# A Macaron block on one core: queue order of the first unit's raw weights, finer pair-sum remainders, and three reorderings

**Profile.** How to read it: one execution, slowest core, us unless ns; L and a number is a source line. 1 busy time by engine, 2 the same in 40 slices (tenths; PEclk the granted TensorE clock), 3 DMA queues, 4 the chain that set the end, 5 groups by cost and what they waited for, 6 DMA issues and landing times.

```text
span 981.5 us, 11624 instructions
## 1 busy us (share of the span) xinstructions
PE 897.3 (91%) x4088; PEld 733.0 (75%) x4088; DVE 610.6 (62%) x1054; ACT 316.7 (32%) x518; POOL 360.3 (37%) x681
## 2 busy tenths in 40 slices
PE   3999998778778779999999989999999899999998
PEld 2776986566666568788888877888888778888877
DVE  6788876776466466855555667555566765444452
ACT  3432545532233233423123244122232431222221
POOL 5974466721212123523233354232243442222221
PEclk9999999999889889999999999999999999999999
DMA  8200000054535439546545555556456657666445
GB/s 322 104 1 0 2 1 2 0 215 171 213 131 199 187 142 298 157 154 193 169 137 179 170 163 150 156 177 181 135 167 192 202 152 225 194 195 194 147 129 172
DMA packets 41594, 149.05 MB, mean 152 GB/s; under 512 B 3520, under 2 KB 3776, under 8 KB 40128
## 3 DMA queue, kind: packets, MB, share of 16 engines
q0 software_dynamic: 29040, 100.93, 33.9%
q1 hardware_dynamic: 12496, 47.37, 12.6%
HBM read 118.14 MB, written 30.15 MB: 151 GB/s over the span
## 4 chain that ended last, share of the span: by engine, by line
PE 71%; DVE 11%; DMA 8%; POOL 4%; ACT 3%; issue 2%; SPq 0%; ACTq 0%; POOLq 0%; DVEq 0%
PE front L1353 13%; PE front L1355 13%; PE front L1354 13%; DMA raw_weights<-wgu 7%; PE acc L1307 7%; PE acc L1308 6%; PE acc L1309 6%; DVE hidden_lo L1174 4%; PE front L444 3%; PE acc L1244 2%; PE acc L1243 2%; PE acc L1242 2%; POOL x_rows L713 1%; PE front L1244 1%; PE front L1243 1%
## 5 line engine op out<-in xcount | busy, mean ns | idle before, releaser
L1353 PE MATMUL front<-row_operands_hi,weight_operands 128*128 128x512 f32 x616 | 246.1, 400 | 36.3 <-DVE snapshots L1137 35.1
L1355 PE MATMUL front<-row_operands_hi,weight_operands 128*128 128x512 f32 x616 | 243.8, 396 | 0.0
L1354 PE MATMUL front<-row_operands_lo,weight_operands 128*128 128x512 f32 x616 | 243.3, 395 | 0.0
L1353 PEld LDWEIGHTS front<-row_operands_hi,weight_operands 128*128 128x128 f32 x616 | 117.1, 190 | 65.7 <-DVE snapshots L1137 37.1
L1307 PE MATMUL acc<-down_weights,hidden_hi 128*128 128x512 f32 x352 | 144.9, 412 | 12.4 <-DVE hidden_lo L1174 11.5
L1137 DVE TENSOR_TENSOR snapshots<-front,snapshots 128x512 f32<-128x512 f32 x132 | 91.1, 690 | 93.8 <-PE front L1355 92.3
L1308 PE MATMUL acc<-down_weights,hidden_hi 128*128 128x512 f32 x352 | 140.7, 400 | 0.0
L1309 PE MATMUL acc<-down_weights,hidden_lo 128*128 128x512 f32 x352 | 140.0, 398 | 0.0
L1355 PEld LDWEIGHTS front<-row_operands_hi,weight_operands 128*128 128x128 f32 x616 | 117.6, 191 | 25.1
L1354 PEld LDWEIGHTS front<-row_operands_lo,weight_operands 128*128 128x128 f32 x616 | 117.5, 191 | 23.5
L1137 DVE TENSOR_TENSOR gate_up<-front,snapshots 128x512 f32<-128x512 f32 x88 | 60.8, 691 | 90.2 <-PE front L1355 90.2
(11 more groups left out here) (159 smaller groups left out, 1331.2 us busy)
## 6 DMA issues: line engine op xcount, KB each, us to landing
weight_operands<-saved_weights POOLq DMA_DIRECT2D x33, 1280.0 KB, 6.3
down_weights<-saved_down POOLq DMA_DIRECT2D x77, 512.0 KB, 4.0
saved_weights<-weight_operands SPq DMA_DIRECT2D x11, 1792.0 KB, 8.1
weight_operands<-saved_weights POOLq DMA_DIRECT2D x33, 512.0 KB, 4.2
raw_weights<-wgu SPq DMA_DIRECT2D x11, 512.0 KB, 7.9
saved_down<-down_weights SPq DMA_DIRECT2D x11, 512.0 KB, 4.0
x_rows<-x_in SPq DMA_DIRECT2D x3, 1024.0 KB, 14.0
out<-x_rows SPq DMA_DIRECT2D x3, 1024.0 KB, 5.0
```

The lines of the kernel that those rows point to most:

```text
L1353: T.matmul(o, wh, xh, start=(j == 0), stop=False)
L1354: T.matmul(o, wh, xl, start=False, stop=False)
L1355: last = T.matmul(o, wl, xh, start=False, stop=(j == 1))
```

**Starting point.**

| what | before |
|---|---|
| time, median of 3 runs | 984.4 us (977.99 to 985.14) |
| profiled execution | 983.38 us, span 981.5 us |
| PE busy, span share | 897.3 us, 91% |
| DVE / ACT / POOL busy | 610.6 / 316.7 / 360.3 us |
| chain: PE / DVE / DMA | 71% / 11% / 8% |
| chain: DMA raw_weights<-wgu | 7% |
| raw load, 512 KB x11: issue to landing | 7.9 us |
| split store, 1792 KB x11: issue to landing | 8.1 us |
| down split store 512 KB, raw down load 256 KB | 4.0, 3.1 us |
| busy from 156 to 186 us (prep items): PE, POOL | 20.26, 24.61 us of 30 |

**Task.**

```python
x = x + 0.5 * quant_ffn0(layernorm(x))      # x @ dequantised(512x512).T + bias
x = x + s4_0(layernorm(x))                  # causal convolution along D = 512
x = x + 0.5 * quant_ffn0(layernorm(x))
x = x + 0.5 * ffn1(layernorm(x))
x = x + s4_1(layernorm(x))
x = x + 0.5 * ffn1(layernorm(x))
# ffn1(x) = (silu(x @ W_gate.T) * (x @ W_up.T)) @ W_down.T
```

**Change tried.** The sync engine queues the raw load of step k+2 ahead of the store of split block k+1. VectorE makes the first two weight sums behind the read of M6 in place of ahead of it, and the other two behind the read of M5. POOL makes the low part of a pair's four sums in four instructions, two and two, at two places. It adds the bias one visit ahead. ScalarE does the norms of a unit's last step behind the first pair's copies and sums.

```diff
--- before.py
+++ after.py
@@ -23,7 +23,7 @@
 FT = (F + P - 1) // P
 CONST_COLUMNS = 5
 BLK = 4
-STATS_AHEAD, RSTD_AHEAD, NORM_AHEAD, XT_AHEAD = 7, 6, 5, 4
+STATS_AHEAD, RSTD_AHEAD, NORM_AHEAD, XT_AHEAD, BIAS_AHEAD = 7, 6, 5, 4, 1
 LN_SLOTS = 8
 XT_SLOTS = 4
 EMB_SLOTS = 2
@@ -495,7 +495,7 @@
             dve.wait_ge(pair_copied, 2 * pair + 2)
             dve.wait_ge(pair_hi, 2 * pair + 2)
             if pair >= 2:
-                dve.wait_ge(sums_lo, pair - 1)
+                dve.wait_ge(sums_lo, 4 * (pair - 1))
             nc.vector.tensor_tensor(t1, bank(b)[:, 0:2, :], XF[w][:], ALU.subtract).then_inc(pair_step, 1)
             nc.vector.tensor_tensor(t3, bank(b)[:, 2:4, :], XG[w][:], ALU.subtract).then_inc(pair_step, 1)
             dve.wait_ge(pair_step, base + 1)
@@ -515,11 +515,13 @@
             act.wait_ge(pair_step, 4 * pair + 4)
             nc.scalar.activation(operand(OPh, T1, T4N + 1, pair % BLK), TS[pair % 2][:], ACT.Copy).then_inc(sums_hi, 1)
 
-        def sums_lo_step(pool, pair):
+        def sums_lo_step(pool, pair, which):
+            s, w = pair % BLK, pair % 2
             pool.wait_ge(sums_hi, pair + 1)
-            nc.gpsimd.tensor_tensor(operand(OPl, T1, T4N + 1, pair % BLK), TS[pair % 2][:],
-                                    operand(OPh, T1, T4N + 1, pair % BLK).bitcast(F32), ALU.subtract
-                                    ).then_inc(sums_lo, 1)
+            for i in which:
+                nc.gpsimd.tensor_tensor(operand(OPl, T1 + i, T1 + i + 1, s), TS[w][:, i:i + 1, :, :],
+                                        operand(OPh, T1 + i, T1 + i + 1, s).bitcast(F32), ALU.subtract
+                                        ).then_inc(sums_lo, 1)
 
         def wait_pair_banks(eng, pair):
             eng.wait_ge(pair_lo, 2 * pair + 2)
@@ -650,9 +652,10 @@
                         load_raw_down(k + 2)
                     if k + 1 < FT:
                         save_down(k + 1)
-                        save_weights(k + 1)
                     if k + 2 < FT:
                         load_raw(k + 2)
+                    if k + 1 < FT:
+                        save_weights(k + 1)
                     if u == 3 and f == 2:
                         store(2, 1, 0, BLK)
                 if u >= 2:
@@ -749,11 +752,13 @@
                 TT(Ri[:, cols], den_i[:, cols], tmp[:, cols], ALU.mult).then_inc(inv_den_ready, 1)
 
             pool.wait_ge(bias_ready, 1)
+            for n in range(BIAS_AHEAD):
+                bias_step(n)
             for n in range(PRE):
-                if ITEMS[n].kind == "quant":
-                    bias_step(n)
                 if n + RSTD_AHEAD < PRE:
                     rstd_step(pool, n + RSTD_AHEAD)
+                if n + BIAS_AHEAD < PRE and ITEMS[n + BIAS_AHEAD].kind == "quant":
+                    bias_step(n + BIAS_AHEAD)
                 if n == NUMERATORS_AT:
                     numerators()
                 if n == 2:
@@ -762,8 +767,9 @@
                     TT(mag[:], mag[:], tmp[:], ALU.add).then_inc(mag_ready, 1)
                 if n in range(4, 4 + KT):
                     invert(n - 4)
-                if n + 3 < PRE and second_of_pair(n + 3):
-                    sums_lo_step(pool, ITEMS[n + 3].number // 2)
+                for later, which in ((3, (0, 1)), (2, (2, 3))):
+                    if n + later < PRE and second_of_pair(n + later):
+                        sums_lo_step(pool, ITEMS[n + later].number // 2, which)
                 if n == PRE - 3:
                     down_weight_lo(pool, 0)
 
@@ -820,8 +826,8 @@
                     rstd_step(pool, n)
                 for j in range(-1, FT - 1):
                     load_down(PASSES * u + FT + j + WD_RING)
-                    if u + 1 < UNITS and j in (0, 2, 4, 6):
-                        sums_lo_step(pool, BLK * (u + 1) + j // 2)
+                    if u + 1 < UNITS and 1 <= j <= 2 * BLK:
+                        sums_lo_step(pool, BLK * (u + 1) + (j - 1) // 2, (0, 1) if j % 2 else (2, 3))
 
 
         @block.scalar
@@ -922,8 +928,6 @@
                     hidden_hi(q, g0)
                 silu(FT * u + FT - 1, g1, C12)
                 second_hidden_hi(u, 0)
-                for n in STATS_OF_STEP[u][FT - 1]:
-                    norm_step(act, n)
                 for j in range(FT):
                     if u + 1 < UNITS and j in (0, 2, 4, 6):
                         pair_copies(act, BLK * (u + 1) + j // 2)
@@ -931,6 +935,9 @@
                         sums_hi_step(act, BLK * (u + 1) + j // 2)
                     if j + 1 < FT:
                         second_hidden_hi(u, j + 1)
+                    if j == 1:
+                        for n in STATS_OF_STEP[u][FT - 1]:
+                            norm_step(act, n)
 
 
         @block.vector
@@ -1153,6 +1160,9 @@
                 if k:
                     dve.wait_ge(h1_made, k)
                 add(k, M5, T_SUM, g1, u2)
+
+            def middle_sums_c(k):
+
                 add(k, M7, U3, u3, u2)
                 dve.wait_ge(front_read, READS * k + T_SUM)
                 add(k, M7, C22, u1, g1)
@@ -1183,12 +1193,13 @@
                 for f in range(FT):
                     k, q = FT * u + f, PASSES * u + f
                     first_gate(k)
+                    middle_sums_a(k)
                     if k + 1 < FT:
                         weight_sums_a(dve, k + 1)
-                    middle_sums_a(k)
+                    middle_sums_b(k)
                     if k + 1 < FT:
                         weight_sums_b(dve, k + 1)
-                    middle_sums_b(k)
+                    middle_sums_c(k)
                     if k + 1 < FT:
                         weight_lows(dve, k + 1)
                     if f == 0 and u:
@@ -1371,7 +1382,7 @@
                         pe.wait_ge(front_read, READS * (k - 1) + C12)
                     product(k, M2, A12, B21)
                     if f == 0:
-                        pe.wait_ge(sums_lo, BLK * (u + 1))
+                        pe.wait_ge(sums_lo, 4 * BLK * (u + 1))
                     if k < FT:
                         pe.wait_ge(w_ready, 3 * k + 3)
                     pe.wait_ge(snap_done, k + 1)
```

**Outcome.** Change in run time: -5.3%.

The kernel now takes 929.5 us (929.07 to 931.26) where it took 982.5 us in the same comparison: a ratio of 0.947, interval 0.943 to 0.951. The profiled execution has a span of 927.6 us.

The account below looks back on a forecast made before the run. The prediction took the first unit to be bound by a loop through a transfer, the raw load. It summed 984.4 - 45 (first unit) - 4 (norm waits) - 2 (down passes) = 933 us, range 920 to 950.

Parts of the forecast that it names:

- The bound of the first unit: First unit's steps: a loop through the raw load makes TensorE wait; about 6.0 us of each 18.2 us is loss.
- The length of the new step: First unit: VectorE's 10.5 us of work nearly fills the step, taken as 13.2 us; 5.0 us less in nine steps.
- What shortens the step: First unit: M5, M7 and the down pass no longer stand behind the load, which lands after 4 to 5 us.
- The term for the light visits: Transposes wait 15.0 us for norms, mostly where POOL is busy; bias ahead and shorter POOL pieces return about 4 us.
- The term for the passes between units: Down passes wait 11.5 us for hidden low parts; shorter POOL pieces and later norms return perhaps 2 us.
- The way to a slower end: First unit: the late store holds the next raw load, transfers run in series, 23 us a step; 1028 us.

**Why the prediction was right, and where its steps were off.**

The time was forecast at 933 us, 920 to 950, and is 929.5. That it came so close is partly luck: the forecast took off 45 us for the first unit, 4 for the light visits and 2 for the passes between units, 51 in all, and the traces show 43, nothing and 11, 54 in all, so that misses of 6 us one way and 9 the other nearly cancel. The main cause of the gain is the place of the raw load in the sync engine's queue. With that one edit in the kernel before, the time fell from 983.0 to 935.4 us, 47.6 us, and the load landed after 4.1 us in place of 7.9. The account closes: 47.6 us by the queue, 11 in the rest of the kernel, less 5.3 that the new order of the weight sums costs, make 53.3 us, and the change took off 53.0.

**The bound of the first unit: right.** The prediction read a loop: the last product of a step frees the buffer, the load is issued, VectorE waits for it at the first weight sum, and TensorE waits for VectorE's read of M6 behind that sum. A row of that kernel's trace shows the loop directly, VectorE's wait for the load (total us, times, longest us; in the changed kernel's trace there is none):

```profile
DVE raw_weights L555 <- DMA raw_weights<-wgu: 37.6, 9, 5.1
```

It put 6.0 us of each 18.2 us step down as lost, some 3.5 to the wait and the rest to the clock. The first unit's steps (553 recorded matmuls in each trace) went from 182 to 139 us; TensorE's waits behind that read fell by 27 us (35.1 to 8.1), and the busy time for the same matmuls fell by 16 us, while the granted clock went from 0.89 to 0.99. The clock's part is the reason why the gain exceeds the waits that the profile lists.

**The length of the new step: right, in part by luck.** VectorE's work of 10.5 us a step was read as nearly filling the step, and 13.2 us was taken for it without a sum. It is 13.25 us, and VectorE's unbroken run from the read of M6 to the read of M4 is what releases the next step. But VectorE is busy for 11.2 us of it (89.81 us in eight steps), and 1.1 us of its run the prediction does not name: a POOL instruction holds the low parts of the weights for that long (2.15 us unhindered, 3.25 here). The forecast 45 us for the first unit measured 43.

**What shortens the step: half wrong.** The prediction gave two causes, first that M5, M7 and the down pass no longer stand behind the load, and then that the load lands earlier. The second does the work. The two edits are two ways past the same wait: the reordered weight sums alone, in the kernel before, took 28.7 us off, the queue's order alone 47.6 us, and together they do not add. Once the load lands after 4 us, VectorE hardly waits for it in the old order (0.23 us), so that the new order has nothing left to win. With the old order of the weight sums put back into the changed kernel it took 923.1 us, 6.4 us less than the change. So this part of the change costs time, 0.4 us in the step read of the two traces: VectorE's pauses in it come to the same in both orders (0.57 and 0.58 us), but the low parts of the weights take 3.25 us in place of 2.94, because they meet a POOL instruction that holds them longer. The prediction named it first among the gains. Of the 6.4 us, 5.3 lie in the first unit's steps (139.5 and 144.8 us from first to last matmul); 1.7 us of the difference between the two traces stand ahead of the first layer's first product, whose start varies by 2.2 us over all the traces of this case.

**The term for the light visits, 4 us: wrong.** It read 15.0 us of transposes waiting for norms as something that the bias ahead and shorter POOL pieces would return. The wait is 15.5 us after, and from the first layer's first product to the first unit's the traces show 176.8 us before and 176.7 after. With the bias put back into its own visit (and the norms back, which act later) they show 177.1. So neither the wait nor the stretch as a whole moved. Inside it the change is 1.4 us slower up to the 73rd transpose (70.9 against 69.5 us from the first product) and as much faster behind it; which part of the change does either is not shown. POOL's high busy share there, 24.61 us of 30, was taken for the cause of the wait without a row that said so.

**The term for the passes between units, 2 us: mis-sized.** The rest of the kernel gave 11 us (601 to 590 us for the same matmuls), nearly all of it the waits for the hidden low parts, which fell from 11.5 to 1.6 us. Two edits share it: with a pair's low parts in one POOL instruction again, at its old place, the kernel took 934.8 us, 5.3 us more than the change, of which its trace shows 3.5 behind the first unit; with the norms put back ahead of the first pair's copies (and the bias back) it took 932.9 us, 3.5 us more. Whether the size of the POOL pieces or their place does it, no run separates.

**The way to a slower end** was the store, now behind the load, holding the next raw load. It did not happen: the store lands 8.2 us after its issue, some 4.7 us before the next load wants its buffer. The changed kernel's raw loads were 13.25 us apart, not 23.

**What to carry to other kernels.**

In an in-order transfer queue, a load that is on the chain goes ahead of a large store that nobody waits for, provided that the store's own deadline (here the buffer's next load) is counted too. When two edits remove one wait, price each with the other in place: the second may have nothing left to remove, and still cost something at its new place. Where TensorE's waits repeat, look at the granted clock beside them, since the matmuls behind each wait run slower as well.

**What the runs showed of the hardware.**

**The clock behind a wait.** TensorE in the kernel before, around one wait of the first unit (start us, us, instruction):

```profile
253.56 0.79 PE L1353 MATMUL front<-row_operands_hi,weight_operands 128*128 128x512 f32 x1 [3.96 <-DVE snapshots L1137]
...
255.43 0.63 PE L1354 MATMUL front<-row_operands_lo,weight_operands 128*128 128x512 f32 x1
...
255.86 0.63 PE L1355 MATMUL front<-row_operands_hi,weight_operands 128*128 128x512 f32 x1
...
260.75 0.40 PE L1354 MATMUL front<-row_operands_lo,weight_operands 128*128 128x512 f32 x1
...
260.99 0.39 PE L1355 MATMUL front<-row_operands_hi,weight_operands 128*128 128x512 f32 x1
```

After the pause the starts are 0.43 us apart (255.43, 255.86), at a granted clock of 0.50 from 254 to 258 us, and later 0.24 us (260.75, 260.99): the 1.2 GHz level, then the 2.4 GHz one. The Trainium skill, "TensorE: Matmul & The Clock Gate", Part 1, names these two levels and says that idleness leads to the lower one; this trace agrees. In the changed kernel the mean clock over eight steps of the first unit (221.63 to 327.67 us) is 1.00.

**POOL holds VectorE.** A POOL instruction on pair sums and a hidden low part of VectorE in the kernel before, then the same two in the changed one:

```profile
398.96 2.41 POOL L520 TENSOR_TENSOR row_operands_lo<-pair_sums,row_operands_hi 128x1024 fp32r<-128x1024 f32 x1
```

```profile
398.88 3.05 DVE L1174 TENSOR_TENSOR hidden_lo<-second_hidden,hidden_hi 128x512 fp32r<-128x512 f32 x1 [0.86 <-ACT hidden_hi L898]
```

```profile
355.65 1.46 POOL L522 TENSOR_TENSOR row_operands_lo<-pair_sums,row_operands_hi 128x256 fp32r<-128x256 f32 x2
```

```profile
355.73 1.93 DVE L1184 TENSOR_TENSOR hidden_lo<-second_hidden,hidden_hi 128x512 fp32r<-128x512 f32 x1
```

The same VectorE instruction takes 0.69 us where POOL is silent. Here it ends 0.56 us after POOL's one instruction (401.37, 401.93) and 0.55 us after POOL's two (357.11, 357.66). So VectorE did not get in between two POOL instructions that follow at once; the same holds for all 22 hidden low parts of the changed kernel that met two pieces, each of which ended 0.55 to 0.56 us after the second piece. A pass now meets two of them, 1.46 us, in place of all four sums, 2.41 us; that this is why TensorE waits less is argued from these rows, since the one run that undoes it also moves the instruction. The Trainium skill, "SBUF — State Buffer", section "Who interferes with whom", says that a VectorE instruction with two inputs in SBUF and a GpSimd instruction that reads SBUF exclude each other for a whole instruction; the trace agrees, and adds that a pair of POOL instructions behaved like one.

The changed kernel pays for the same thing in the first unit. VectorE's low parts of the weights met no POOL instruction in this step of the kernel before, and in the changed one they meet POOL's low part of the down weights:

```profile
256.08 1.28 POOL L580 TENSOR_TENSOR down_weights<-raw_down,down_weights 128x512 fp32r<-128x512 f32 x1 [7.93 <-ACT down_weights L576]
```

```profile
257.73 2.15 DVE L571 TENSOR_TENSOR weight_operands<-raw_weights,weight_operands 128x768 fp32r<-128x768 f32 x3
```

```profile
246.70 1.42 POOL L582 TENSOR_TENSOR down_weights<-raw_down,down_weights 128x512 fp32r<-128x512 f32 x1 [4.72 <-ACT down_weights L578]
```

There the same three VectorE instructions took 3.25 us (246.03 to 249.28), 1.1 us more, and they lie on the chain of the step. No run here moves POOL's instruction away.

**Transfers in a queue.** The 512 KB load landed 7.9 us after its issue behind the 1792 KB store, and 4.2 us with the store behind it, while the store's own 8.1 us became 8.2. The issues in one step of the kernel before:

```profile
261.57 0.42 SPq L621 DMA_DIRECT2D saved_weights<-weight_operands  x1
263.46 0.33 SPq L616 DMA_DIRECT2D raw_weights<-wgu  x1
```
